# A vision tower kernel: the patch weight loaded once and copied on chip, with more fillers ahead of the convolution

## The chip, the cores and the metric

The kernel runs on one core of a Trainium2 chip, in float32 except for two bf16 mask matrices. The metric is the device time of one execution in microseconds (us); the median of the runs of a kernel is compared with that of the other.

## What is computed

A tower of nine blocks on 64 images of 112 x 112. Only the first step, the patch embedding, is touched by the change:

```python
p = _unfold(x, 64, 25, 64, 12)            # rows 0..63 of each image, 8 patches of 64 x 25, 12 columns apart
h = gelu(einsum('bnk,kd->bnd', p, weight) + bias)     # weight: (64*25, 64), k = row*25 + column
# then on h of (64 images, 8 tokens, 64 features), each behind a layernorm and added to h:
# sigmoid attention, token-choosing MLP, masked 8-head attention, top-2 of 8 experts MLP,
# 4-head attention with relative positions, tree of 255 nodes, similarity attention over all 512 tokens,
# and a last block with rotary attention and top-2 of 8 gated experts
```

All of it is one dependent chain over 512 tokens (4 tiles of 128), so what ends late at the start is late for everything behind it.

## The kernel before, in words

The program is written by hand, one instruction stream for each engine, with semaphores between them. Nothing is planned by a compiler: the order on an engine is the order in the file. The streams that matter here:

- **SP's queue (SyncE)** issues the four image loads first (L275 to L278, order 0, 2, 1, 3): images are put into `imgs` (part of `region_a`), groups 0 and 1 of 32 images on partitions 0 to 63 and 64 to 127, the first 16 images of each group (t = 0) ahead of the second 16 (t = 1). Then `tok_b`, then, once GpSimd has zeroed `padded` (L386), all other weights in the order in which the blocks want them: `l0_in`, `rows_in`, `l1_in`, `heads_in` (the last of these is `bo2`, L326), `tree_in` and so on.
- **ScalarE** issues two transfers of the same patch weight into `tok_nat` (part of `region_c`), one to each half of the partitions, since both image groups need it on their own partitions (L468, L469). It then loads an activation table, waits for the weight, and copies the first 12 of the 25 weight columns into the left half of `tok_w` (part of `region_b`, L475). Then for each t: it waits for the images, copies the first pixels (L482) and those of columns 1 to 5 (L484) into dense form, evacuates the convolution's result and applies GELU (both by the helper `evac`, L454).
- **VectorE** sets three rows of ones and zeros (L735, L736), waits for the weight, copies weight columns 12 to 23 into the right half of `tok_w` (L739), then pixel columns 6 to 8 and 9 to 11 for each t (L744, L745), and adds the two halves of the result (L749).
- **TensorE** begins with `stay_busy(0, 14)`: 14 matmuls of 128x512 in bf16 on the mask matrices, whose result nobody reads (L1160, called fillers below; the helper is used at 25 or so places). It then waits for the weight and the first pixels, and runs the convolution in two rounds (t = 0, 1): two groups at L1189, two at L1192 (weight column 24, straight from `tok_nat`) and 11 x 2 at L1200. Each float32 matmul shows as two in the trace. The wait ahead of c = 1 is for L484. Behind each round stand fillers, the transposes of the tokens (L1209) and more fillers.
- **TensorE, later**: behind the first attention it waits for `heads_in` (L1236), transposes the weights of the later blocks (L1238, L1240), and ScalarE copies them out (L509 to L526) before it centres the second layernorm (`centre`, L460).

Of the kernel before, what the change touches and what calls it, by code (L numbers as in the profile page):

```python
# [14 lines left out]
P = 128  # L15
D = 64
# [3 lines left out]
ACT = mybir.ActivationFunctionType  # L20
# [5 lines left out]
PATCH_H, PATCH_W, PATCH_STEP = 64, 25, 12  # L26
# [38 lines left out]
def bc(ap, axis, n):  # L65

    ap = ap.unsqueeze(axis)
    shape = list(ap.shape)
    shape[axis] = n
    return ap.broadcast_to(tuple(shape))  # L70


def vit_tower(nc, a, rope_dram, rel_dram, out):
    ctx = ExitStack()
    with ctx:
# [30 lines left out]
        def sem(name):  # L106
            name = STEP[name][0] if name in STEP else name
            if name not in sems:
                sems[name] = ctx.enter_context(nc.semaphore(name))
            return sems[name]  # L110
# [10 lines left out]
        def views(region, *shapes):  # L121

            at = 0
            for shape in shapes:
                n = int(np.prod(shape))
                names = " ".join("abc"[:len(shape)])
                yield region[:, at:at + n].rearrange(f"p ({names}) -> p {names}", **dict(zip("abc", shape)))
                at += n
# [14 lines left out]

        key_pads, qt1, v1 = views(region_b, (8, T), (4, T), (Q, 512))
        _, qk4, v4 = views(region_b, (8, T), (4, T), (Q, P))
        z_t, zbuf, pathw_t = views(region_b, (2, T), (2, Q * 2 * D), (2, T))
        tok_w, px = views(region_b, (PATCH_STEP, 2 * D), (PATCH_STEP - 1, (N_IMG // 2) * (SEQ + 1)))
        zbuf = zbuf.rearrange("p b (q s d) -> p b q s d", q=Q, s=2)
        tok_nat, = views(region_c, (PATCH_W, D))
# [301 lines left out]
        def _(act):  # L451
# [13 lines left out]
                act.activation(table_probe[:, :], table_probe[:, :], func)  # L465

            tw = a["L0_tok_weight"].rearrange("(r c) d -> r c d", c=PATCH_W)
            for group in range(2):  # L468
                act.dma_start(tok_nat[group * PATCH_H:(group + 1) * PATCH_H, :, :], tw).then_inc(sem("tok_w_in"), 16)  # L469

            act.wait_ge(*nth("probe_zeroed"))
            table_for(ACT.Gelu)

            act.wait_ge(sem("tok_w_in"), 32)
            act.activation(tok_w[:, 0:PATCH_STEP, 0:D], tok_nat[:, 0:PATCH_STEP, :], ACT.Copy)\  # L475
               .then_inc(sem("tok_w_split"), 1)

            by_image = lambda ap: ap.rearrange("p (g j) -> p g j", g=GRP)
            for t in range(2):
# [189 lines left out]
        def _(dve):  # L669
# [64 lines left out]
            for i in range(3):  # L734
                link(dve.memset(xt[i][D:P, :], 0.0))  # L735
                dve.memset(xt[i][D:D + 1, :], 1.0).then_inc(sem("bias_ones"), 1)  # L736

            dve.wait_ge(sem("tok_w_in"), 32)
            dve.tensor_copy(tok_w[:, 0:PATCH_STEP, D:2 * D], tok_nat[:, PATCH_STEP:2 * PATCH_STEP, :])\  # L739
               .then_inc(sem("tok_w_split"), 1)  # L740
            by_image = lambda ap: ap.rearrange("p (g j) -> p g j", g=GRP)
            for t in range(2):
# [402 lines left out]
        def _(pe):  # L1145
# [10 lines left out]
            def stay_busy(b, n):  # L1156


                for _ in range(n):
                    pe.matmul(bank[b][:, :], ident_b[:, :], bc(other_b[:, :], 1, 4), start=True, stop=True)  # L1160
# [16 lines left out]


            pe.wait_ge(sem("masks_b"), 2)
            stay_busy(0, 14)  # L1180
            pe.wait_ge(sem("tok_w_split"), 2)
            groups = [(group, slice(group * PATCH_H, (group + 1) * PATCH_H)) for group in range(2)]
            for t in range(2):
                mine = slice(t * GRP, (t + 1) * GRP)
# [471 lines left out]
```

## Time and profile before

| | |
|---|---|
| median of 3 runs | 331.2 us (329.37 to 331.71) |
| profiled execution | 332.37 us, span 330.7 us |
| mean granted clock of TensorE | 0.965 |
| busy: PE, weight load, VectorE, ScalarE, GpSimd | 91%, 56%, 44%, 31%, 12% |
| bytes moved | 10.58 MB, mean 32 GB/s |

PE is TensorE's matmul, PEld its weight load, DVE VectorE, ACT ScalarE, POOL GpSimd, SP SyncE; a q behind the name is the engine's issuing queue. All times are us from the start of the span unless marked ns. PE's share contains the fillers, which do no work, so 91% does not say that TensorE is the bound.

### The profile page before, as it was taken

How to read it: one execution, taken by the hardware profiler on the slowest of the kernel's cores; microseconds unless marked ns; L12 is line 12 of the kernel's file. 1: busy time of each engine (PE TensorE's matmuls, PEld its weight loads, DVE VectorE, ACT ScalarE, POOL GpSimd, SP SyncE). 2: the span in 40 equal slices, each digit the busy share in tenths (PEclk: the TensorE clock that was granted, in tenths of full speed). 3: DMA queues.
4: the chain of work that ended last, by engine and by line, in shares of the span. 5: the costliest groups of instructions: out<-in, count | busy, mean ns of one | idle time of the engine just before them, and what ended most of it. 6: DMA issues, size and time to landing. Idle time of an engine off the chain costs nothing.

```text
span 330.7 us, 4322 instructions
## 1 busy us (share of the span) xinstructions
PE 300.8 (91%) x1579; PEld 184.5 (56%) x1579; DVE 144.6 (44%) x412; ACT 104.0 (31%) x216; POOL 38.6 (12%) x85
## 2 busy tenths in 40 slices
PE   5598998998989999979979999999899997999984
PEld 2473564766754786656554444454556475546544
DVE  3214446585044235471491111140815684348552
ACT  1335543334426552532651111111440102143220
POOL 8002601000022001000000000000421200323200
PEclk9699999999995999999999999999999997999996
DMA  7932199992000000000000000000000000000000
GB/s 161 180 82 66 43 211 154 159 155 33 2 0 0 2 1 2 0 0 2 0 0 0 0 2 0 0 0 3 2 0 2 0 0 0 2 0 0 0 0 17
DMA packets 31872, 10.58 MB, mean 32 GB/s; under 512 B 30420, under 2 KB 31531, under 8 KB 31854
## 3 DMA queue, kind: packets, MB, share of 16 engines
q1 hardware_dynamic: 31694, 9.53, 19.1%
q10 hardware_dynamic: 160, 0.82, 1.1%
q8 instruction: 11, 0.18, 0.2%
q14 instruction: 7, 0.06, 0.1%
HBM read 10.21 MB, written 0.13 MB: 31 GB/s over the span
## 4 chain that ended last, share of the span: by engine, by line
PE 67%; DVE 12%; issue 11%; ACT 4%; DMA 3%; POOL 2%; DVEq 0%; SPq 0%; POOLq 0%; ACTq 0%
PE bank L1507 17%; PE bank L1615 5%; PE bank L1160 5%; PE bank L1378 4%; DMA region_a<-in_x_dram 3%; PE bank L1388 3%; PE bank L1200 2%; PE bank L1342 2%; PE bank L1306 2%; POOL rs L403 2%; PE bank L1604 2%; PE bank L1498 2%; PE bank L1601 2%; PE bank L1349 1%; PE bank L1567 1%
## 5 line engine op out<-in xcount | busy, mean ns | idle before, releaser
L1160 PE MATMUL bank<-other_b,ident_b 128*128 128x512 bf16 x262 | 64.8, 392 | 4.5 <-POOL other_b L383 3.3
L1507 PE MATMUL bank<-w2s,region_b 128*128 128x512 f32 (+1 forms) x120 | 54.0, 592 | 0.0
L454 ACT ACTIVATE region_b<-bank 128x512 f32<-128x512 f32 (+4 forms) x45 | 25.1, 567 | 83.7 <-PE bank L1498 48.8
L1160 PEld LDWEIGHTS bank<-other_b,ident_b 128*128 128x128 bf16 x262 | 25.3, 101 | 34.8 <-issue 6.2
L1507 PEld LDWEIGHTS bank<-w2s,region_b 128*128 128x128 f32 x120 | 21.6, 190 | 21.5 <-issue 21.5
L403 POOL TENSOR_TENSOR rs<-var,half_neg 128x4 f32<-128x4 f32 x12 | 12.1, 1011 | 167.6 <-DVE var L695 127.7
L1007 DVE TENSOR_TENSOR region_b<-x,upath 128x512 f32<-128x512 f32 x17 | 11.7, 692 | 38.7 <-PE bank L1498 38.3
L454 ACT ACTIVATE region_a<-bank 128x512 f32<-128x512 f32 (+2 forms) x29 | 17.3, 595 | 27.1 <-PE bank L1615 11.8
L1615 PE MATMUL bank<-xt,padded 128*128 128x512 f32 (+1 forms) x48 | 21.5, 597 | 0.0
L460 ACT ACTIVATE xc<-h,mv 128x64 f32<-128x64 f32 x32 | 8.5, 344 | 26.9 <-DVE var L695 26.9
L454 ACT ACTIVATE att_t<-bank 128x512 f32<-128x512 f32 x16 | 9.4, 597 | 15.9 <-PE bank L1456 6.0
L1615 PEld LDWEIGHTS bank<-xt,padded 128*128 128x128 f32 (+1 forms) x48 | 8.5, 184 | 9.8 <-issue 9.3
L1498 PEld LDWEIGHTS bank<-ident,region_b 128*128 128x128 f32 x68 | 8.3, 141 | 9.5 <-issue 7.4
L813 DVE TENSOR_REDUCE comp<-bank 128x32 f32<-128x512 f32 x16 | 10.7, 689 | 3.4 <-PE bank L1306 2.3
L843 DVE TENSOR_TENSOR region_c<-comp,same 128x512 f32<-128x512 f32 x16 | 10.5, 689 | 3.3 <-PE bank L1334 2.7
L1498 PE MATMUL bank<-ident,region_b 128*128 128x128 f32 x68 | 10.4, 275 | 1.6 <-DVE region_b L1007 1.6
L425 POOL TENSOR_TENSOR region_a<-region_a 128x256 f32<-128x256 f32 (+1 forms) x4 | 2.4, 591 | 74.7 <-DVE region_a L1038 74.5
L465 ACT ACT_TABLE_LOAD x8 | 10.3, 1283 | 2.2 <-issue 2.0
L924 DVE TENSOR_TENSOR ytmp<-bank,gates 128x256 f32<-128x256 f32 x8 | 3.4, 425 | 15.4 <-PE bank L1378 15.4
L1388 PE MATMUL bank<-region_a,f_w 64*128 64x512 f32 x32 | 9.9, 747 | 0.0
L1113 DVE TENSOR_TENSOR ht<-region_a,bank 128x512 f32<-128x512 f32 x8 | 5.5, 684 | 9.7 <-PE bank L1604 6.7
L1604 PE MATMUL bank<-w2e_t,ht 128*128 (+1 forms) x64 | 9.6, 275 | 0.0
(294 smaller groups left out, 452.6 us busy)
## 6 DMA issues: line engine op xcount, KB each, us to landing
w2s<-in_L_ffn_w2s_dram SPq DMA_DIRECT2D x2, 2032.0 KB, 23.4
region_a<-in_x_dram SPq DMA_DIRECT2D x4, 448.0 KB, 10.6
f_w<-in_L_ffn_W_dram SPq DMA_DIRECT2D x4, 256.0 KB, 5.1
region_c<-in_L_tok_weight_dram ACTq DMA_DIRECT2D x2, 400.0 KB, 6.1
w_nat<-in_L_ffn_w_dram SPq DMA_DIRECT2D x2, 320.0 KB, 3.8
w2e_nat<-in_L_ffn_w_dram SPq DMA_DIRECT2D x1, 340.0 KB, 5.1
padded<-in_L_attn_Wq_dram SPq DMA_DIRECT2D x1, 128.0 KB
padded<-in_L_attn_Wk_dram SPq DMA_DIRECT2D x1, 128.0 KB
```

The source lines that it names most:

```text
L403: pool.tensor_tensor(rs[:, row, :], var2[:, row, :], half_neg[:, :], ALU.pow)\
L454: return act.activation(dst, src, func, **kw).then_inc(sem(done), 1)
L813: dve.reduce_max(comp[:, 4 * n:4 * n + 4, :], bank[b][:, :].rearrange("p (k g j) -> p k j g", k=4, g=GRP), axis=X)\
L843: dve.tensor_tensor(wide[:, n % 2, :].rearrange("p (k g j) -> p k g j", k=4, g=GRP), bc(comp[:, 4 * n:4 * n + 4, :], 2, GRP), bc(bc(same[: ...
L1007: dve.tensor_tensor(zbuf[:, s, :, :, :], bc(xs[5][:, :, :], 2, 2), bc(upath[:, :, ds(k, 1), :].rearrange("p q k s -> p q (k s)"), 3, D), A ...
L1160: pe.matmul(bank[b][:, :], ident_b[:, :], bc(other_b[:, :], 1, 4), start=True, stop=True)
L1378: last = pe.matmul(tiles(1 + s)[:, q, :], hidden1[i % 2][:, s, c, tok(q)], f1_w2[:, e, c, :], start=(c == 0), stop=(c == 1))
L1388: pe.matmul(bank[4 + 2 * s + c][:, :], f1_w1[rows, i, c * P:(c + 1) * P], x4_twice[rows, :], start=True, stop=True).then_inc(sem("f1_up"), 1)
L1498: last = pe.transpose(bank[s][:, tok(q)], zbuf[:, s, q, :, :].rearrange("p a d -> p (a d)"), ident[:, :])
L1507: last = pe.matmul(bank[4 + q][:, :], z_t[:, s, tok(q)], weights, start=first, stop=final, skip_group_check=True)
L1604: last = pe.matmul(tiles(6, P)[:, q, s * D:(s + 1) * D], ht[:, s, 0, tok(q)], w2e_t[:, 0, ds((i * 2 + s) * D, D)], start=False, stop=(s == 1))
L1615: pe.matmul(bank[3 * s + c][0:m, :], e3_slot[:, s, c * P:c * P + m], xt[9][:, :], start=True, stop=True).then_inc(sem("f3_up"), 1)
```

## The change

The second transfer of the patch weight goes; the first fills partitions 0 to 63 only. ScalarE and VectorE each write their half of `tok_w` in two copies, one for each half of the partitions, both from partitions 0 to 63. VectorE copies weight column 24 to partitions 64 to 127 of `tok_nat`, since L1192 reads it there. TensorE waits for five such copies instead of two, and runs 22 fillers instead of 14 ahead of the convolution.

```diff
             tw = a["L0_tok_weight"].rearrange("(r c) d -> r c d", c=PATCH_W)
-            for group in range(2):
-                act.dma_start(tok_nat[group * PATCH_H:(group + 1) * PATCH_H, :, :], tw).then_inc(sem("tok_w_in"), 16)
+            act.dma_start(tok_nat[0:PATCH_H, :, :], tw).then_inc(sem("tok_w_in"), 16)
...
-            act.wait_ge(sem("tok_w_in"), 32)
-            act.activation(tok_w[:, 0:PATCH_STEP, 0:D], tok_nat[:, 0:PATCH_STEP, :], ACT.Copy)\
-               .then_inc(sem("tok_w_split"), 1)
+            act.wait_ge(sem("tok_w_in"), 16)
+            for group in range(2):
+                act.activation(tok_w[group * PATCH_H:(group + 1) * PATCH_H, 0:PATCH_STEP, 0:D],
+                               tok_nat[0:PATCH_H, 0:PATCH_STEP, :], ACT.Copy).then_inc(sem("tok_w_split"), 1)
...
-            dve.wait_ge(sem("tok_w_in"), 32)
-            dve.tensor_copy(tok_w[:, 0:PATCH_STEP, D:2 * D], tok_nat[:, PATCH_STEP:2 * PATCH_STEP, :])\
+            dve.wait_ge(sem("tok_w_in"), 16)
+            for group in range(2):
+                dve.tensor_copy(tok_w[group * PATCH_H:(group + 1) * PATCH_H, 0:PATCH_STEP, D:2 * D],
+                                tok_nat[0:PATCH_H, PATCH_STEP:2 * PATCH_STEP, :]).then_inc(sem("tok_w_split"), 1)
+            dve.tensor_copy(tok_nat[PATCH_H:P, PATCH_W - 1, :], tok_nat[0:PATCH_H, PATCH_W - 1, :])\
                .then_inc(sem("tok_w_split"), 1)
...
             pe.wait_ge(sem("masks_b"), 2)
-            stay_busy(0, 14)
-            pe.wait_ge(sem("tok_w_split"), 2)
+            stay_busy(0, 22)
+            pe.wait_ge(sem("tok_w_split"), 5)
```

## Rows read from the trace of the kernel before

**Rows 1.** The page: busy engines, and the chain that ended last.

```profile
PE 300.8 (91%) x1579; PEld 184.5 (56%) x1579; DVE 144.6 (44%) x412; ACT 104.0 (31%) x216; POOL 38.6 (12%) x85
...
PE 67%; DVE 12%; issue 11%; ACT 4%; DMA 3%; POOL 2%; DVEq 0%; SPq 0%; POOLq 0%; ACTq 0%
```

**Rows 2.** The chain in order of time, its beginning: start, length, what.

```profile
1.62 10.03 DMA region_a<-in_x_dram
```

**Rows 3.** Timeline of the opening: start, us, engine, line, operation, [idle before <-releaser].

```profile
3.32 5.09 PE L1160 MATMUL bank<-other_b,ident_b 128*128 128x512 bf16 x14 [3.32 <-POOL other_b L383]
...
3.46 3.59 POOL L386 MEMSET padded<- 128x4200 f32 x1
...
9.33 0.84 ACT L475 ACTIVATE region_b<-region_c 128x768 f32<-128x768 f32 x1 [5.79 <-DMA region_c<-in_L_tok_weight_dram]
9.33 0.56 DVE L739 COPY region_b<-region_c 128x768 f32<-128x768 f32 x1 [4.84 <-DMA region_c<-in_L_tok_weight_dram]
...
11.68 0.49 ACT L482 ACTIVATE region_a<-region_a 128x160 f32<-128x160 f32 x1 [1.50 <-DMA region_a<-in_x_dram]
...
12.07 1.45 ACT L484 ACTIVATE region_b<-region_a 128x720 f32<-128x720 f32 x1
...
12.31 0.85 PE L1189 MATMUL bank<-region_a,region_b 64*128 64x144 f32 x4 [3.89 <-ACT region_a L482]
...
13.71 4.78 PE L1200 MATMUL bank<-region_b 64*128 64x144 f32 x44
...
18.58 0.44 ACT L454 ACTIVATE region_b<-bank 64x128 f32<-64x128 f32 x2 [5.07 <-PE bank L1200]
```

**Rows 4.** Stretches: length, busy time and count by engine, PEclk, DMA share, GB/s.

```profile
3.32:7.20 3.88, 3.88 (x10) 1.37 (x11) 0.97 (x2) 0.21 (x2) 3.88 (x4) 1.00 1.16 221
7.20:8.43 1.23, 1.22 (x6) 0.37 (x4) 0.00 (x0) 0.00 (x0) 1.08 (x8) 1.00 0.91 179
8.43:12.31 3.88, 0.00 (x1) 0.03 (x1) 1.19 (x3) 1.48 (x3) 0.00 (x0) 0.78 1.20 200
...
13.71:18.41 4.70, 4.70 (x46) 4.56 (x44) 0.00 (x0) 0.00 (x0) 0.00 (x0) 0.60 0.55 84
...
22.15:25.05 2.90, 2.90 (x47) 2.75 (x45) 0.00 (x0) 0.00 (x0) 0.00 (x0) 1.00 0.33 87
...
99.30:106.20 6.90, 6.90 (x20) 2.96 (x21) 4.10 (x15) 4.59 (x8) 0.80 (x1) 0.51 0.00 0
143.70:147.10 3.40, 1.80 (x11) 0.89 (x10) 2.74 (x8) 1.97 (x4) 0.00 (x0) 1.00 0.00 0
```

**Rows 5.** DMA queues at 4 to 6, 6 to 8, 8 to 10 us.

```profile
q1 hardware_dynamic: 858, 0.38, 117.8%
...
q10 hardware_dynamic: 69, 0.39, 85.7%
q1 hardware_dynamic: 126, 0.05, 17.0%
...
q1 hardware_dynamic: 903, 0.40, 117.4%
```

**Rows 6.** From issue to landing: patch weight; last image load; patch bias.

```profile
DMA to landing us min/median/max: 4.3/6.1/7.9
...
region_a<-in_x_dram SPq DMA_DIRECT2D x1, 448.0 KB, 11.1
...
tok_b<-in_L_tok_bias_dram SPq DMA_DIRECT2D x1, 0.2 KB, 7.3
```

**Rows 7.** Timeline around the later weights, and SP's one wait for a transfer.

```profile
35.27 0.41 SPq L272 DMA_DIRECT2D bo<-in_L_attn_bo_dram  x1
...
38.28 0.66 PE L1238 MATMUL bank<-ident,wnat 64*64 64x64 f32 x8
...
39.24 0.77 ACT L509 ACTIVATE padded<-bank 64x64 f32<-64x64 f32 x6 [1.33 <-PE bank L1240]
...
SPq L75 <- DMA out_dram<-yacc: 1.6, 1, 1.6
```

In rows 5 the numbers are packets, MB and the time of the packets as a share of 16 engines; q10 is ScalarE's queue, q1 SP's. In rows 6 the two issues of the patch weight start at 0.80 and 1.4, the last image load at 5.0, the patch bias at 8.94.

## Prediction

> **What bounds the kernel now.** I read the page first. TensorE is on the chain of work for 67% of the span, DMA for 3% [rows 1]; the kernel is one dependent chain, and its DMA share lies in one place. So the chain in order of time comes next: it begins with the image transfer, 10.03 us of it, until 11.65 [rows 2]. The timeline of the opening shows what hangs on it [rows 3]. ScalarE and VectorE have the patch weight split by 9.33 + 0.84 = 10.17 and then sit idle until the images land; L482 starts at 11.68, the convolution's first matmul at 12.31 and, behind L484 (which ends at 12.07 + 1.45 = 13.52), L1200 at 13.71. The weight is therefore not the last to come: the images are, by 1.5 us.
>
> The stretches say what TensorE's clock does meanwhile [rows 4]. The 14 fillers run in two paces. From 3.32 to 7.20 about nine of them pass, 0.43 us each; from 7.20 to 8.43 the other five, some 0.22 us each (the counts in the rows hold the neighbour that straddles the edge). The column for the clock shows 1.00 in both, but the pace is that of the lower level (1.2 GHz) in the first and of the full one (2.4 GHz) in the second. Then TensorE is idle for 3.9 us, until 12.31, and the granted clock falls inside that gap (mean 0.78). Round 0 of L1200 runs mostly at half clock: 4.70 us at a mean of 0.60, where the same 44 matmuls of round 1 take 2.90 us at 1.00. That is 1.80 us on the chain. The opening thus holds two losses that the change can reach: the images' wait for the DMA engines, and a cold TensorE.
>
> **The transfer.** Both copies of the weight are issued at 0.80 and 1.4 and land after 4.3 and 7.9 us, at 5.1 and 9.3 [rows 6]. The queues show when the second one moved [rows 5]. SP's queue, the images, passed 858 packets from 4 to 6 us and 903 from 8 to 10, some 445 in a us. From 6 to 8 it passed only 126, while ScalarE's queue moved 69 packets with 0.39 MB, the second weight. Without it the images pass about 890 there: 764 packets more, at 445 a us 1.7 us. The engines are saturated on either side of it (117% against 86 + 17%), so nothing else would slow the images instead. The first images then land at 11.65 - 1.7 = 9.95. Bounds: nothing, if the images were not held by the weight but by their own issue, and 2.0, the whole stretch. I take 1.7.
>
> **The copies.** The weight lands at 5.1 instead of 9.3. ScalarE does L475 twice. A copy's time goes by the elements in a partition, and these stay 768, so I charge 0.84 each: 6.8. VectorE does 0.56 twice and a copy of 64 elements, below 0.2: 6.5 [rows 3]. No row shows such a copy on 64 partitions or from the lower half to the upper one. If each cost double, ScalarE would end at 8.5 and VectorE at 7.8; if it cost less, nothing changes. The cover is ScalarE's and VectorE's wait for the images until 9.95, 1.4 us even so. Were that cover gone, the excess would go to the chain one for one. Behind these copies ScalarE queues L482 and L484, VectorE L744 and L745; all of them wait for the images anyway.
>
> VectorE's copies now run while GpSimd zeroes `padded`, from 3.46 to 7.05 [rows 3]; before, GpSimd was idle at 9.33. In the trace no VectorE copy meets a GpSimd instruction at the opening, so the rows do not settle whether one holds up the other. Bounds from them: nothing, or VectorE stands until 7.05, then needs 1.3 us and whatever short GpSimd instructions slip between, ending near 8.8; the other way GpSimd would zero `padded` 1.3 us late, at 8.3, which SP asks for only behind its issue of the bias, about 9.5. I take nothing, and both ends are hidden under 9.95. The Trainium skill (SBUF — State Buffer, Who interferes with whom) says that VectorE in its two-port copy mode and GpSimd exclude each other for a whole instruction, which speaks against this change. By that rule the cover of VectorE's copies shrinks to 1.2 us and the sum stays as it is; that overlap is not in the trace of before.
>
> **The fillers.** Eight more, behind 8.43, at 0.22: they end at about 10.15 [rows 4]. With images at 9.95 the first pixels are there 0.63 us later (12.31 - 11.68), so L1189 starts at 10.6. The fillers end before that by 0.4 us. If the clock rises later than here, they run longer at 0.43. All 22 at that pace would be 9.5 us, until 12.8, which would delay L1189 by 2.2 us but L1200, gated by L484, by only about 1.6. I take no delay, since most of them run at the fast pace here.
>
> **The clock.** TensorE's gap of 3.9 us becomes one of 0.4 us, then L1189 and L1192 at full pace, 0.8 us (21.34 to 22.15 in round 1), then up to 0.6 us of waiting for L484, which ends at 9.95 + 1.87 = 11.8. L1200 starts at 13.71 - 1.7 = 12.0. Ahead of it TensorE has been idle for 1.0 us in two pieces. If the clock stays up, round 0 takes 2.90: the gain is 1.80. If it falls all the same, nothing. On this trace I would take the whole 1.80. But the moments at which the clock changes are not tied to the program: the runs of before differ by 2.3 us, more than the waits explain, and in an execution in which the clock rose sooner, less of round 0 was slow. So for the median I take 1.1, between 0 and 1.80 and nearer to the row.
>
> **What is late next.** At the end of round 0 everything stands 1.7 + 1.8 = 3.5 us earlier at most. The bias lands at 8.94 + 7.3 = 16.24 [rows 6]; ScalarE asks for it at 18.58 [rows 3]. After, it lands at 14.5 and is asked for at 15.1: hidden, with 0.6 us left. The images of round 1 landed at about 16.1; SP's queue brings them at 14.4, and ScalarE wants them past 16. Further on SP's issues all move by the 1.7 us, since its queue was held by the images, while TensorE moves by up to 3.5. They meet at `heads_in`, whose last transfer is issued from 35.27 to 35.68 [rows 7]. TensorE starts its transposes at 38.28. After: issued by 33.98, wanted at 34.8. The landing behind an issue is not shown for it; the nearest row is the output's 1.6 us, which gives 35.6 and a wait of 0.8; the other end is no wait. ScalarE's copies (39.24) and the second layernorm stand behind it, so it would count in full. I take 0 with the median's 2.8 us of lead and 0.2 with the full 3.5.
>
> **The sum.** Against the profiled execution (span 330.7, time 332.37): 1.7 + 1.8 - 0.2 = 3.3, which gives 329.1. Its time lies 1.2 above the median. For the median: 1.7 + 1.1 = 2.8, 331.2 - 2.8 = 328.4. A measurement of this kernel tells about 1% (3.3 us) from no change, so the forecast lies just inside it.
>
> **The rivals.**
>
> *The clock falls anyway.* The 1.0 us of idle ahead of L1200, in a run where the fillers end early, is enough; the fall between 8.43 and 12.31 shows that one gap does it, the 1.00 at 143.70 to 147.10, with TensorE busy 1.80 of 3.40, that a broken stretch need not [rows 4]. Only the 1.7 remains: 329.5.
>
> *The images are not moved.* If SP's issue paces them rather than the engines, the second weight was free. Against it: q1 held 445 packets a us wherever q10 was quiet. Then only the clock counts; TensorE's gap is 2.2 us, and 0 to 1.8 come: 330.1.
>
> *Slower: a further fall of the clock later on.* Everything behind the opening moves against the moments at which the clock is decided. At 143.70 to 147.10, TensorE busy for 1.80 of 3.40, the clock held; the stretch 99.30 to 106.20 shows what a fall costs, 6.9 us at half clock with TensorE busy throughout, so up to 3.4 us. With the opening's 1.7 and no clock gain there: 331.2 - 1.7 + 3.4 = 332.9. It decides as soon as more than 3.4 us (5.6 with the full forecast) are added at half clock. Such a move can as well spare a fall: 328.4 - 3.4 = 325.0.
>
> *The change does not do what it says.* The copies end behind the images, because they cost more than twice the rows, or exclude GpSimd's work several times over. From 9.95 on each us costs one: with 11 for the last copy, 329.5.
>
> **How the numbers follow.** The forecast case, both gains between 2.3 and 3.5: 0.54. The clock falls anyway: 0.16. The images are not moved: 0.08. A further fall: 0.08; a fall spared: 0.08. Late copies: 0.06. The range is 326.3 to 331.4: it contains the forecast case (327.7 to 328.9), both one-gain cases and the late copies, and leaves out most of the two cases of later falls. Faster by over 1% is a time below 327.9. That is the part of the forecast case with nearly the whole clock gain, under half of it (0.24), and the spared fall (0.08): 0.32. Slower by over 1% is above 334.5 and needs two added falls: 0.05, out of the 0.08. The rest, 0.63, lies within 1%.
>
> **What would show it.** In the changed kernel's timeline: L475 and L739 twice each from about 5.2, the small copy behind; SP's queue at 440 packets a us from 4 us on with no dip; L482 at about 10.0; L1160 until about 10.2; L1189 at 10.6; L1200 of round 0 at 12.0 with a mean near 66 ns from one matmul to the next, and a PEclk of 1.00 over it; then the rest of the program unchanged but for its start. The prediction is wrong if L482 does not move, if a stretch at 0.50 still lies over round 0, if ScalarE's first GELU now waits for the bias, or if L1238 waits by more than 1 us.

## The result, and the profile after

The changed kernel takes 325.39 us in the median of 4 runs (324.44 to 328.05), the kernel before 330.44 (4 runs, 329.37 to 331.71). The ratio is 0.9859, 95% interval 0.9815 to 0.9903: 4.7 us less, with 3.2 to 6.1 covered. The prediction said 328.4, range 326.3 to 331.4. The direction and both mechanisms were right; the size was not, and the time lies below the range. The ratios of the experiments below leave out, as slow, the runs over 1.5% above the fastest of the same kernel (two of twelve in `again`, `once14` and `twice22`, two of six in `best`, one of six in `split484` and `best2`); over all its runs the mean of `again`, the change once more, lies 3.9 us under that of the kernel before, that of `best` 3.2.

The profiled execution of the changed kernel took 328.05 us, with a span of 326.2 against 330.7. First its chain in order of time, which begins as before (start, length, what):

```profile
1.62 7.80 DMA region_a<-in_x_dram
9.44 0.48 ACT region_a L482
9.93 1.36 ACT region_b L484
11.34 3.02 PE bank L1203 x44
```

The images are there at 9.42 instead of 11.65 [rows 2]. Between L482 and the convolution's L1203 the chain now runs over ScalarE's copy L484; before, it went from L482 straight on to TensorE's L1189.

The timeline of the opening (columns as in [rows 3]; all lines of the TensorE block have moved by 3, so L1189, L1192 and L1200 are now L1192, L1195 and L1203):

```profile
3.31 6.23 PE L1163 MATMUL bank<-other_b,ident_b 128*128 128x512 bf16 x22 [3.31 <-POOL other_b L383]
...
3.45 3.59 POOL L386 MEMSET padded<- 128x4200 f32 x1
...
4.95 1.71 ACT L475 ACTIVATE region_b<-region_c 64x768 f32<-64x768 f32 x2 [2.05 <-DMA region_c<-in_L_tok_weight_dram]
4.95 3.48 DVE L740 COPY region_b<-region_c 64x768 f32<-64x768 f32 x2 [0.46 <-DMA region_c<-in_L_tok_weight_dram]
...
8.35 0.22 DVE L742 COPY region_c<-region_c 64x64 f32<-64x64 f32 x1
...
9.44 0.48 ACT L482 ACTIVATE region_a<-region_a 128x160 f32<-128x160 f32 x1 [2.79 <-DMA region_a<-in_x_dram]
...
9.84 1.45 ACT L484 ACTIVATE region_b<-region_a 128x720 f32<-128x720 f32 x1
...
10.07 0.52 PE L1192 MATMUL bank<-region_a,region_b 64*128 64x144 f32 x4 [0.54 <-ACT region_a L482]
...
11.34 2.96 PE L1203 MATMUL bank<-region_b 64*128 64x144 f32 x44 [0.38 <-ACT region_b L484]
...
14.40 0.44 ACT L454 ACTIVATE region_b<-bank 64x128 f32<-64x128 f32 x2 [3.12 <-PE bank L1203]
```

TensorE stands for 0.54 us ahead of L1192, where it stood for 3.9, and for 0.38 ahead of L1203. ScalarE's two copies take what was charged (1.71). VectorE's two take 3.48 us instead of 1.12, and still end, with the small one, at 8.57, 0.9 us ahead of the images.

The stretches (columns as in [rows 4]) and the queue of the images at 4 to 6 and 6 to 8 us (columns as in [rows 5]):

```profile
5.99:9.40 3.41, 3.41 (x17) 1.36 (x14) 2.55 (x3) 0.67 (x1) 2.96 (x9) 1.00 1.19 208
...
10.07:11.34 1.27, 0.88 (x9) 0.50 (x9) 0.60 (x2) 1.21 (x1) 0.00 (x0) 1.00 1.19 209
11.34:14.23 2.89, 2.89 (x44) 2.75 (x44) 0.00 (x0) 0.00 (x0) 0.00 (x0) 1.00 0.97 150
...
17.97:20.86 2.89, 2.89 (x46) 2.75 (x44) 0.00 (x0) 0.00 (x0) 0.00 (x0) 1.00 0.44 121
```

```profile
q1 hardware_dynamic: 883, 0.39, 119.9%
...
q1 hardware_dynamic: 943, 0.42, 119.2%
```

Round 0 takes 2.89 us at full clock, as round 1 does. The dip of [rows 5], 126 packets from 6 to 8, is gone. At the end of round 0 the profile stands 18.41 - 14.23 = 4.18 us ahead.

That lead is still whole behind the later weights:

```profile
32.44 0.41 SPq L272 DMA_DIRECT2D bo<-in_L_attn_bo_dram  x1
...
34.10 0.66 PE L1241 MATMUL bank<-ident,wnat 64*64 64x64 f32 x8
```

The last issue of `heads_in` moved by 2.83, the transposes by 4.18 [rows 7], and TensorE did not wait for it.

### The profile page after: what moved, and what is told of

It reads as the page before. It is cut to its first block, busy times and chain, and to the rows that moved or that the text cites. A ratio compares the mean times of both kernels' runs of the same rounds, so it can differ in the third digit from the quotient of the medians.

```text
span 326.2 us, 4340 instructions
## 1 busy us (share of the span) xinstructions
PE 300.5 (92%) x1587; PEld 184.4 (57%) x1587; DVE 149.1 (46%) x414; ACT 104.5 (32%) x217; POOL 39.2 (12%) x85
## 4 chain that ended last, share of the span: by engine, by line
PE 67%; DVE 11%; issue 11%; ACT 4%; DMA 2%; POOL 2%; DVEq 0%; SPq 0%; POOLq 0%; ACTq 0%
PE bank L1510 17%; PE bank L1163 6%; PE bank L1618 5%; PE bank L1381 4%; DMA region_a<-in_x_dram 2%; PE bank L1345 2%; PE bank L1309 2%; PE bank L1607 2%; PE bank L1501 2%; PE bank L1391 2%; POOL rs L403 2%; PE bank L1203 2%; PE bank L1604 2%; PE bank L1352 1%; PE bank L1570 1%
## 5 line engine op out<-in xcount | busy, mean ns | idle before, releaser
L1163 PE MATMUL bank<-other_b,ident_b 128*128 128x512 bf16 x270 | 67.3, 395 | 4.5 <-POOL other_b L383 3.3
L1163 PEld LDWEIGHTS bank<-other_b,ident_b 128*128 128x128 bf16 x270 | 26.6, 103 | 35.8 <-issue 6.9
L1604 PE MATMUL bank<-w2e_t,ht 106*128 (+1 forms) x32 | 7.3, 312 | 2.3 <-DVE ht L1119 2.3
L1309 PEld LDWEIGHTS bank<-region_b 128*128 128x128 f32 x64 | 8.4, 192 | 1.6 <-issue 1.3
```

The source lines that it names most:

```text
L1309: last = pe.matmul(bank[b][:, tok(q)], qt1[:, c, tok(q)], key_pads[:, h, tok(q)], start=False, stop=(q == Q - 1))
L1604: pe.matmul(bank[6][:, tok(q)], ht[0:D + TAIL, 0, 1, tok(q)], w2e_t[0:D + TAIL, 1, ds(i * 2 * D, 2 * D)], start=True, stop=False)
```

## The experiments

Each kernel ran on one chip beside the kernel before, whose medians there were 330.9 us (`again`, `before2`, `once14`, `twice22`), 331.1 (`padsplit`, `once14b`, `split484`, `best`) and 331.4 (the other four). "Under before" is worked out from the ratio; the 95% interval stands behind each ratio. What was expected was put on record before each run and is quoted: "theory A" is the account held most likely, the others are its rivals.

**The change again, and the kernel before again.** Both unedited.

> The changed kernel once more, with its profile. Theory A (both gains of the opening come in full: images 2.2 us earlier, round 0 of the convolution at full clock 1.8 us): the convolution's L1203 starts near 11.3 and takes 2.9 us in this execution too, and the median lies 4 to 5 us under the kernel before. Theory B (the opening gives 3.5 us or less as a rule, and the rest of the measured 5 us came from where the clock happened to fall later on): 2.5 to 3.5 us under it, with the later falls in other places and with another total.

> The kernel before once more, for a second profile of its opening and as a measure of what two equal kernels differ by. Theory A: round 0 of the convolution (L1200) again runs mostly at half clock, 4.2 to 4.7 us instead of 2.9, since its gap of 3.9 us is there in every execution. The discount that the prediction made (on average only 1.1 us of the 1.8) expects an execution with 3.5 to 4.2 us here. The median is within 1 us of the kernel before.

`again`: ratio 0.9872 (0.9840 to 0.9905), 4.2 us under before. `before2`: 1.0007 (0.9972 to 1.0042). Round 0 of `before2` (L1200), then of `again` (L1203):

```profile
13.30:17.86 4.56, 4.56 (x44) 4.42 (x45) 0.00 (x0) 0.00 (x0) 0.00 (x0) 0.63 0.61 95
```

```profile
11.60:14.49 2.89, 2.89 (x44) 2.75 (x45) 0.00 (x0) 0.00 (x0) 0.00 (x0) 1.00 0.97 147
```

A second execution of the kernel before loses 4.56 - 2.90 = 1.66 us there, next to the first one's 1.80. By the prediction's discount such an execution was expected at 3.5 to 4.2 us; this one gives it no support. L482 started at 11.41 in `before2` and 9.69 in `again`.

**The two parts apart.**

```diff
# once14: the change, but
-            stay_busy(0, 22)
+            stay_busy(0, 14)
# twice22: the kernel before, but
-            stay_busy(0, 14)
+            stay_busy(0, 22)
```

> The transfer part alone: the weight loaded once and copied on chip, but 14 fillers. Both theories: L482 at 9.4, 2.2 us earlier than before. TensorE then stands from about 8 to 10.07. Theory A: that gap still brings the clock down, so of the convolution's 1.8 us little comes, L1203 of round 0 takes 3.5 to 4.7 us, and the median is 2.2 to 3.0 us under the kernel before. Rival C (earlier images alone are enough for the clock, the eight fillers do nothing): L1203 takes 2.9 us and the median equals that of the changed kernel, 4 to 5 us under before.

> The fillers alone: two transfers as before, 22 fillers. Both theories: L482 at 11.65 and L1200 at 13.7 as before. Theory A: TensorE stands from about 10 to 12.3, which is long enough for a fall in some executions; gain 0 to 1.8 us, likeliest 1. If the two parts are simply additive (rival D), once14 and twice22 together give the 5 us of the change; if each needs the other, their sum is smaller.

`once14`: 0.9907 (0.9869 to 0.9945), 3.1 us under before. `twice22`: 0.9948 (0.9913 to 0.9983), 1.7 us under. Their sum, 4.8, is that of the whole (3.8 to 4.7 in three measurements) within the intervals. So neither part needs the other, as rival D said. Whether they add up exactly is not shown: each of these numbers has an interval of 2 us or more, and `once14` already holds executions in which the clock did not fall. The profile of `once14` was a surprise, its gap and its round 0:

```profile
7.93:10.20 2.27, 0.00 (x0) 0.03 (x1) 1.28 (x4) 0.63 (x2) 1.02 (x5) 1.00 1.18 208
11.46:14.36 2.90, 2.90 (x45) 2.76 (x45) 0.00 (x0) 0.00 (x0) 0.00 (x0) 1.00 0.87 139
```

TensorE stood for 2.3 us and the clock held. In `twice22` it stood for 1.9 us, the clock held over that, and yet most of round 0 (4.57 us at a mean of 0.63) was slow. The opening in the profile of `twice22` thus shows nothing of the 1.7 us that its runs gain: one profile shows one of several courses. So `once14` was run again:

> The weight loaded once with 14 fillers, a second time. The first time gave 0.9907 of the kernel before, against 0.9872 with 22 fillers, and its profile showed round 0 at full clock. Theory A: the gap of 2.3 us ahead of the convolution brings the clock down in part of the executions, so it is again 0.5 to 1.5 us over the kernel with 22 fillers; this profile may show either. Rival C (the eight fillers are worth nothing once the images are early): equal to 22 fillers within 0.5 us, at 4.2 us under before.

`once14b`: 0.9932 (0.9890 to 0.9973), 2.3 us under before, and this time, with a shorter gap (8.55 to 10.43), round 0 was slow:

```profile
11.69:15.86 4.17, 4.17 (x45) 4.02 (x45) 0.00 (x0) 0.00 (x0) 0.00 (x0) 0.68 0.76 114
```

With 14 fillers and early images the clock fell in one of two profiles; with 22 fillers and early images it fell in the opening in none of eight (the change three times, and the five edited kernels below). In the runs the eight fillers are worth 0.7 to 2.4 us between the centres (0.9907 and 0.9932 against 0.9885, 0.9872 and 0.9859), but the intervals overlap, so what they buy on top of the early images is likely and not shown.

**The clock by itself.**

```diff
# twice30: the kernel before, but
-            stay_busy(0, 14)
+            stay_busy(0, 30)
```

> The kernel before with 30 fillers instead of 14 and the two transfers left as they are: the clock's part by itself. The fillers end at 11 to 12.2, with the images at 11.4 to 11.7 and first pixels at 12.0 to 12.3. Theory A (the clock is worth 1.7 to 1.8 us, in nearly every execution, whenever TensorE is kept busy): L1200 of round 0 takes 2.9 us, and the mean of the fast runs lies 1.5 to 2.2 us under the kernel before. The prediction's discounted value expects 1.1. Rival: fillers that run at the slow pace push L1189 past 12.3 and the gain is below 1.

0.9950 (0.9910 to 0.9990), 1.7 us under before (331.4 x 0.0050). Round 0 of `twice30`:

```profile
13.35:16.25 2.90, 2.90 (x46) 2.75 (x45) 0.00 (x0) 0.00 (x0) 0.00 (x0) 1.00 1.03 158
```

The round ends 4.80 us behind the start of L482 (11.45), where it took 6.73 and 6.45 in the two profiles of before: 1.6 to 1.9 us for the clock, in the trace. The runs give 1.7, with an interval of 0.3 to 3.0, so they agree with the whole price of the gap but would allow the discounted 1.1 as well; the traces decide. The fillers ran until past 12.5 and moved L1189 to 12.51, which L484 covered.

**Why VectorE's copies took 3.5 us.**

```diff
# padsplit: the change, but
-            pool.memset(padded[:, :], 0.0).then_inc(sem("padded_zeroed"), 1)
+            for part in range(8):
+                last = pool.memset(padded[:, part * 525:(part + 1) * 525], 0.0)
+            last.then_inc(sem("padded_zeroed"), 1)
# padlink: the same, with each of the first seven inside link(...), which waits for it to end
```

> The changed kernel with GpSimd's zeroing of padded (one memset of 4200 elements, 3.6 us) cut into eight of 525. In the changed kernel VectorE's first copy of the weight took 2.9 us instead of 0.55. Theory A (GpSimd and the copy exclude each other for a whole instruction): the copy now waits for a piece of some 0.5 us only, the three copies are done by about 7 instead of 8.6, and padded is ready later than 7.04 by what the copies take. Rival C (the copy is slow for another reason, such as writing 64 partitions beside an image transfer): it still takes 2 to 3 us. Both: no change of the median within 1 us, since the images come at 9.4 to 9.7 anyway.

> As padsplit, but behind each of the first seven pieces GpSimd waits for the piece to end before it goes on. In padsplit the eight back-to-back pieces held VectorE's copy up as long as the single memset did (until about 7.9). Theory A (GpSimd keeps VectorE's copy out as long as its own instructions follow one another, and lets it in at a real pause): the first copy now ends at about 6 and all three by 7.5. Rival C (the copy is slow for a reason outside GpSimd): it ends at about 7.9 as in all runs so far. The images at 9.4 to 9.8 hide either.

`padsplit`: the first copy took 3.07 us, no shorter, so the expectation of A as it was written failed (each line gives the shortest, median and longest in ns):

```profile
L742 DVE COPY region_b<-region_c x2: 555/1812/3070, 5.1 to 8.2; 64x768 f32<-64x768 f32 x2
```

`padlink` (one run, 325.57 us) gives the same line, then GpSimd and VectorE in the timeline:

```profile
L742 DVE COPY region_b<-region_c x2: 552/704/856, 5.1 to 5.7; 64x768 f32<-64x768 f32 x2
```

```profile
3.45 4.75 POOL L387 MEMSET padded<- 128x525 f32 x7
...
6.45 0.60 DVE L744 COPY region_c<-region_c 64x64 f32<-64x64 f32 x1
...
8.25 0.54 POOL L388 MEMSET padded<- 128x525 f32 x1
```

The copies took 0.86 and 0.55 us, and all three ended at 7.05 instead of 8.57. Only GpSimd's timing differs, so it is GpSimd that keeps the copy out. It is not for one instruction: in `padsplit` the copy, there from 5.06 on, did not get in between any of the pieces that were left, in `padlink`, where GpSimd pauses, it was done 0.3 us later than without any wait. What lets it in without a pause is open: in the change and in `padsplit` it got in just ahead of the memset of `half_neg`, which then took 0.50 us instead of the 0.10 of before, though GpSimd's instructions follow one another there as well. None of this moves the chain: `padlink` has round 0 at 11.31 to 14.21, the changed kernel at 11.34 to 14.23. `padsplit` ended round 0 at 14.38 as well. Its ratio of 0.9928 (0.9896 to 0.9961) lies 1.9 us above that of `again`, where less than 1 was expected, for a reason that its opening does not show and that was not found. Its compared runs had a mean granted clock of 0.978, those of `again` 0.986, so more of their time ran at the lower level; where, the one profile (0.986) does not show.

**Can more be had?** L1203 waits 0.4 us for L484, and five fillers stand between the rounds while the next pixels are ready.

```diff
# split484: the change, but columns 1, 2 and columns 3 to 5 are copied apart
-                act.activation(px_of(1, 6, t), pixels(1, 6, t), ACT.Copy).then_inc(sem("px_by_act"), 1)
+                act.activation(px_of(1, 3, t), pixels(1, 3, t), ACT.Copy).then_inc(sem("px_by_act"), 1)
+                act.activation(px_of(3, 6, t), pixels(3, 6, t), ACT.Copy).then_inc(sem("px_by_act"), 1)
...
-                    if c == 1:
-                        pe.wait_ge(sem("px_by_act"), 2 * t + 2)
+                    if c in (1, 3):
+                        pe.wait_ge(sem("px_by_act"), 3 * t + (c + 3) // 2)
# best, best2: split484, and
-                stay_busy(4, 5)
+                stay_busy(4, 5 if t else 2)
```

> The changed kernel with ScalarE's copy of the pixel columns 1 to 5 (L484, 1.45 us) cut in two, columns 1 and 2, then 3 to 5, each with its own count, since in the changed kernel L1203 waits 0.4 us for L484 after the images are there. Theory A (the chain now runs over the images, L482 and L484): L1203 of round 0 starts at 10.9 to 11.1 instead of 11.34 to 11.6 and then waits 0.1 us once, 0.3 us gained; nothing in round 1, where fillers stand ahead of it. Rival: the further instruction on ScalarE costs as much as it gives, 0.

> split484 with 2 instead of 5 fillers between the rounds of the convolution. Theory A: TensorE reaches round 1 of L1192 when the first pixels are there, 0.6 us earlier than behind five fillers, and L1203 starts as soon as the first part of the split copy is done: 0.6 to 0.9 us more than split484, 5 us under the kernel before in all. Rival: the shorter fillers let the clock fall in some executions, and the gain is lost or worse (0.3 to 1.7 us slower than split484).

> The changed kernel a third time, beside best2 on the same chip, since the runs of one kernel lie in groups (324.4, 325.2 to 326.2, 327 to 328) by where the clock falls later. Theory A (transfer 2.0 and clock 1.8 in the opening, the rest of the program the same on average): 3.3 to 4.3 us under the kernel before. Theory B (a part of the gain comes from fewer later falls): more than 4.7.

> The kernel called best a second time. Its profile showed round 1 of the convolution ending at 20.2, against 20.9 to 21.1 in the profiles of the changed kernel. Theory A: 0.7 to 0.9 us under again2, if the later falls are alike. Rival (the later falls depend on it and decide): any difference from -1.5 to 1.5.

Ratios: `split484` 0.9862 (0.9805 to 0.9920), `best` 0.9843 (0.9785 to 0.9901), `best2` 0.9853 (0.9790 to 0.9916), and, beside the last, the changed kernel as `again2` 0.9885 (0.9832 to 0.9937). In `split484` round 0 started at 11.13, as theory A had it, and the gain met the next thing in line, the patch bias:

```profile
7.24 2.13 SPq L272 DMA_DIRECT2D tok_b<-in_L_tok_bias_dram  x1
...
11.13 3.02 PE L1204 MATMUL bank<-region_b 64*128 64x144 f32 x44
...
14.32 0.44 ACT L454 ACTIVATE region_b<-bank 64x128 f32<-64x128 f32 x2 [2.70 <-DMA tok_b<-in_L_tok_bias_dram]
```

In `best` round 1 ended at 20.20, in `best2` at 20.75; in the change, `again` and `again2` at 20.86, 21.12 and 21.27. That is 0.6 us between the means. The runs do not confirm it: the ratio of `best2` lies under that of `again2` (0.9853 against 0.9885, 1.1 us), but the intervals overlap, and the medians of all runs of the three versions (327.16, 327.69 and 327.29 us) are no lower than that of `again2` (326.88). That a version beats the change is not shown. In `best2` the clock rose late, the 22 fillers lasted until 11.1, and round 0 began at 11.87: there the fillers took what the split had given.

**The openings side by side**, each from its own profile:

| kernel | L482 starts | round 0 starts | takes | ends |
|---|---|---|---|---|
| before | 11.68 | 13.71 | 4.70 | 18.41 |
| before2 | 11.41 | 13.30 | 4.56 | 17.86 |
| twice22 | 11.53 | 13.42 | 4.57 | 17.99 |
| twice30 | 11.45 | 13.35 | 2.90 | 16.25 |
| once14b | 9.80 | 11.69 | 4.17 | 15.86 |
| once14 | 9.57 | 11.46 | 2.90 | 14.36 |
| the change | 9.44 | 11.34 | 2.89 | 14.23 |
| again | 9.69 | 11.60 | 2.89 | 14.49 |
| again2 | 9.78 | 11.75 | 2.90 | 14.65 |

## Why the prediction was right or wrong

**The clock: the step that failed.** On the trace the prediction had the whole 1.80 us, and then took 1.1 "for the median", because the runs of before differ by 2.3 us and the clock changes at moments of its own. The traces show it at its full size: 1.66 and 1.80 us in two executions of before, 1.6 to 1.9 between these and `twice30`; the runs of `twice30` give 1.7. What was wrong is the inference: the spread of the runs goes with the clock, but, as far as the traces show, hardly with the opening. Both executions of before that were profiled had the fall there. It came at different moments, and still cost nearly the same: the clock was low from about 10.6 to 17.4 us in before and from 13.6 to 17.0 in `before2`, but what lay ahead of L1200 was idle or covered by L484. The granted clocks of the other runs fit this: none of the 73 compared runs of before beside the experiments had a mean above 0.983, while runs of the change reached 0.993. The variation that the traces show lies further on. Behind L1252 / L1255 (the same matmul) the way to L1420 / L1423 took 89.72 us in before (43.71 to 133.43) and 89.39 in the change's profile (39.51 to 128.90), but 87.46 in `again` (39.77 to 127.23): the mean granted clock of this stretch was 0.96, 0.96 and 1.00. Such variation touches both kernels and was no reason to shorten a term of the opening.

**The transfer: mechanism right, 1.7 too small.** The four profiles with two transfers start L482 at 11.52 on average, the five with one (table above) at 9.66: 1.9 us, and 2.24 in the pair that was predicted. The 764 packets are only those of the dip from 6 to 8 us at the pace of before. In the change's profile the images' queue passed 943 there, and more from 4 to 6 (883 against 858) and from 3 to 4 (130 against 51), where the second weight had been in the way as well: 921 packets more in all by 8 us, which at some 465 in a us are 2.0. The upper end of 2.0, the whole stretch, was for the same reason no bound.

**The sum.** 1.9 for the transfer and 1.7 for the clock make 3.6, against 3.8 to 4.7 in the three ratios of the changed kernel (0.9885, 0.9872, 0.9859). Counting the ends of round 0, the mean of before and `before2` is 18.14, that of the change's three profiles 14.46: 3.7. All three intervals contain it. The first measurement, of four runs, is the most favourable of the three; over all 22 runs of the changed kernel the mean is 326.6 us, over the 73 of before 330.6, which makes 4.0. Whether what lies above 3.7 is more than chance cannot be told from these runs. The profiles show where it may come from: between 20 us and 315 us the clock was low for about 10 us in each of the two profiles of before, and for 10, 3 and 7 us in the change's three.

Both terms at their measured size would have given 331.2 - 3.6 = 327.6, inside the interval of the ratio and inside the predicted range. So the mis-sized clock term alone does not explain 325.39. Of the 2.2 us from there, 0.8 is the kernel before itself, whose median was 330.44 with the fourth run. The other 1.4 go with the four runs at hand: two of them had a mean granted clock of 0.993, which only one of the other 18 runs of the changed kernel reached. Why the clock is spared later on in some executions stays open. The range ended at 326.3 because it was laid around the discounted forecast and only one rival, of small chance, lay below.

**What was late next.** Right on all points but one size: the bias stayed hidden with little left (it lands at 6.97 + 7.1 = 14.1 and is asked for at 14.40, and it showed up once `split484` started round 0 at 11.13), the images of round 1 too, and `heads_in` cost nothing. The 0.2 us charged for it in the full case fell away because SP's issues moved by 2.8 us rather than 1.7.

**The copies.** ScalarE as charged. For VectorE the prediction left it open whether GpSimd holds it up, with an end near 8.8; it ended at 8.57. The Trainium skill (SBUF — State Buffer, Who interferes with whom) was right that the two exclude each other. Where it says for the whole instruction, the trace shows more: in `padsplit` a run of eight back-to-back memsets of 0.53 us each drew the copy out to 3.07 us, in `padlink`, with pauses between them, it took 0.86.

**The fillers.** L1192 started at 10.07 and not 10.6, because the images were there 0.5 us earlier than forecast; the fillers, whose pace doubled at about 6.0 here, were done at 9.54 and out of its way. In `again` and `again2` they were not: they ran until 10.6 and 11.0 and put L1192 off to 10.52 and 10.94, which L484 covered to within 0.1 us. "No delay" was thus right for the chain and not for L1192.

**The rivals.** In the opening the clock fell in none of the three profiles of the change itself. It did fall with 14 fillers and one transfer in one of two. That the images would not move was wrong. A fall spared later on was priced at 325.0, next to the measured 325.39, and two of the four first runs (324.62 and 324.44, both at 0.993) look like it. In the change's own profile falls came at 87.9 and 122.0 instead, where before had its longest from 99.3 to 106.2 [rows 4]. Over all runs the mean moves by no more than the intervals allow.

## What to carry to other kernels

A term of the chain that the trace shows plainly goes into the forecast at its full size; spread between runs is a reason for a wider range, and only for a smaller term once it is known that the spread comes from that place. When TensorE has to wait for a transfer at the start, as here, two things can be bought separately: whatever shares the DMA engines with that transfer and is not needed first (1.9 us here), and fillers until the wait ends (1.7 us). How many fillers are enough can't be read from one profile, since the same kernel (`once14`, `once14b`) ran round 0 at full and at half clock in two executions; compare many runs, with intervals. And a median of four runs can lie a us or more from that of many, when the clock falls in some executions and not in others.

## What the runs showed of the hardware that was not expected

The clock can fall behind a stretch in which TensorE's row shows no idle time at all. Two falls of the changed kernel's profile, with the stretch ahead of each:

```profile
84.50:87.90 3.40, 3.40 (x29) 3.03 (x27) 0.00 (x0) 0.60 (x1) 0.00 (x0) 1.00 0.00 0
87.90:91.30 3.40, 3.40 (x15) 2.30 (x15) 1.41 (x9) 0.00 (x0) 0.00 (x0) 0.50 0.00 0
...
118.60:122.00 3.40, 3.40 (x31) 3.33 (x31) 1.52 (x5) 0.00 (x0) 0.00 (x0) 1.00 0.03 5
122.00:125.50 3.50, 3.50 (x12) 1.71 (x12) 1.93 (x12) 1.22 (x6) 1.01 (x1) 0.51 0.00 0
```

Ahead of both stand mostly float32 matmuls with 64 columns, where the weight loads fill nearly the whole time (3.03 and 3.33 us of 3.40). That is not the whole cause: in `again` the same matmuls run from 84.76 to 88.16, busy for 3.40 of 3.40 us with 3.03 of weight loads, and the clock stays at 1.00 behind them. So a busy share of 100% was no sign that the clock is safe, and the same work kept it in one execution and lost it in the other; why is open. And a zeroing memset on GpSimd, which looks free beside the other engines, drew out a VectorE copy within the on-chip memory by 2.3 us.
